# The scale of a ball point, by token instead of in all rows

### What does this kernel compute?

```python
def poincare_fully_connected(x, z, r, c):          # c = 1
    lam = 2 / (1 - c * sum(x * x, axis=-1))
    z_norm = max(norm(z, axis=0), 1e-15)
    inner = x @ (z / z_norm)
    v = 2 * z_norm * arcsinh(lam * inner * cosh(2 * r) - (lam - 1) * sinh(2 * r))
    w = sinh(v)
    return w / (1 + sqrt(1 + c * sum(w * w, axis=-1)))      # the scale of a point

# x: 16 sequences x 2048 tokens x 1024, 16 heads of 64
h = layernorm(x)
Q, K = poincare(h, z_q, b_q), poincare(h, z_k, b_k)
V = h @ w_v.T + b_v
att = softmax(Q K^T / 8) V                          # for each head
x = x + layernorm(att)
h = layernorm(x); prev = h shifted by one token
xr = mu_r * h + (1 - mu_r) * prev;  xk = mu_k * h + (1 - mu_k) * prev
out = sigmoid(xr @ W_r.T) * (relu(xk @ W_k.T) ** 2 @ W_v.T)
return x + layernorm(out)
```

### Which lines change?

Tails that run before attention keep their four passes (`sc_rows`, the code as it was). Those that run beside attention use `sc_cols`: thirty-two matmuls with the squares as the stationary operand and one column of ones as the moving one put the sums of 512 tokens into a PSUM tile of 128 rows by 4 columns, one number for each token. On that tile VectorE, a power on GpSimd and VectorE make the scale. VectorE multiplies the identity by each of the four columns, and a matmul of ones with the four diagonals brings the scale back into all partitions; it is copied from PSUM to SBUF as bf16, and the block is multiplied by it as before. The copy goes to VectorE while attention runs. The bank is given back after this copy; before, it was given back after the first of the four passes.

```diff
--- before.py
+++ after.py
@@ -144,7 +144,7 @@
         a = smc[:, j * NCH:(j + 1) * NCH]
         return a if i is None else a[:, i:i + 1]
 
-    C_LNHALF, C_MHALF = 0, 4
+    C_HALF, C_MHALF, C_LNHALF = 0, 4, 8
 
     ksl = [sb("ksl%d" % i, SEQ, BF16) for i in range(2)]
     qsl = [sb("qsl%d" % i, QB, BF16) for i in range(2)]
@@ -257,6 +257,7 @@
         tk_c.append(dma("y", lambda y, n=n: y.dma_start(
             out=smcol(n), in_=pp_in[n]), "c_" + n))
     tk_bv = dma("g", lambda g: g.dma_start(out=bv_row[:], in_=bv_in), "c2")
+    tk_cst = V(lambda v: v.memset(cst[:, C_HALF:C_HALF + 4], 0.5))
     tk_cst = V(lambda v: v.memset(cst[:, C_LNHALF:C_LNHALF + 1],
                                   float(np.log(0.5))))
     tk_cst = V(lambda v: v.memset(cst[:, C_MHALF:C_MHALF + 4], -0.5))
@@ -284,6 +285,7 @@
     bh = [sb("bh%d" % i, NCH * QB // 2, BF16, es_t, "right")
           for i in range(4)]
     a_sc = sb("a_sc", QB, F32, es_t, "right")
+    a_sc4 = sb("a_sc4", 4, F32, es_t, "right")
     a_scb = [sb("a_scb%d" % i, QB, BF16, es_t, "right") for i in range(2)]
 
     v_st = [sb("v_st%d" % i, 2 * D, BF16, es_a) for i in range(2)]
@@ -751,19 +753,8 @@
             un["tw"].append(V(lambda v: v.tensor_mul(hb[:], a, a), [t9],
                               1.22))
 
-    def a_tail(un, ahead, every):
-
-        s, b, which, wi = un["s"], un["b"], un["which"], un["wi"]
-        wt = w8[wi]
-        base = un["bh"]
-        tw = un["tw"]
-        while len(tw) < 2:
-            yield 0.5
-        yield p.till(*tw) + 0.5
-        bi = take_bank()
-        while bi is None:
-            yield 0.2
-            bi = take_bank()
+    def sc_rows(bi, base, tw, wi):
+
         tok = None
         for dc in range(NCH):
             while p.busy["t"] > p.now + 0.6:
@@ -800,11 +791,85 @@
             [q3, tk_cst, A["scb_free"][wi % 2]])
         A["sc_free"] = q4
         yield p.till(q4)
+        return q4
+
+    def sc_cols(bi, base, tw, wi):
+
+
+        tok = None
+        for tt in range(4):
+            while p.busy["t"] > p.now + 0.6:
+                yield pe_ready(0.6)
+            for dc in range(NCH):
+                at = (dc % 4) * QB + tt * 128
+                tok = T(lambda t, dc=dc, tt=tt, at=at: t.matmul(
+                    banks[bi][:, tt:tt + 1],
+                    bh[base + dc // 4][:, at:at + 128], ones_bf[:, 0:1],
+                    start=(dc == 0), stop=(dc == NCH - 1),
+                    skip_group_check=True), tw + [bank_free[bi]],
+                    1 if (tt == 3 and dc in (3, 7)) else 0, 0.065)
+                if tt == 3 and dc == 3:
+                    A["bh_free"][base] = tok
+            yield 0.0
+        A["bh_free"][base + 1] = tok
+        yield p.till(tok)
+        while A["sc_busy"]:
+            yield 0.2
+        A["sc_busy"] = True
+        scb = a_scb[wi % 2]
+        sc = a_sc4[:]
+        q1 = V(lambda v: v.tensor_scalar(
+            sc, banks[bi][:, 0:4], 0.25, 1.0, ALU.mult, ALU.add),
+            [tok, A.get("sc4_free")], 0.16)
+        q2 = G(lambda g: g.tensor_tensor(
+            sc, sc, cst[:, C_HALF:C_HALF + 4], ALU.pow), [q1, tk_cst])
+        yield p.till(q2)
+        q3 = V(lambda v: v.tensor_scalar(
+            sc, sc, 1.0, 2.0, ALU.add, ALU.mult), [q2], 0.16)
+        q3 = V(lambda v: v.reciprocal(sc, sc), [q3], 0.18)
+        yield from dve(0.4)
+        for tt in range(4):
+            q4 = V(lambda v, tt=tt: v.tensor_scalar(
+                scb[:, tt * 128:(tt + 1) * 128], ident_bf[:],
+                sc[:, tt:tt + 1], None, ALU.mult),
+                [q3, tk_c[0], A["scb_free"][wi % 2]], 0.2)
+        A["sc4_free"] = q4
+        yield p.till(q4)
+        q5 = T(lambda t: t.matmul(
+            banks[bi], ones_bf[:], scb[:], start=True, stop=True,
+            skip_group_check=True), [q4, tk_c[1]], 1)
+        yield p.till(q5)
+        if on_act(0.6, 0.69):
+            q6 = S(lambda s_: s_.activation(scb[:], banks[bi], AF.Identity),
+                   [q5, A["scb_free"][wi % 2]], 0.6)
+        else:
+            q6 = V(lambda v: v.tensor_copy(scb[:], banks[bi]),
+                   [q5, A["scb_free"][wi % 2]], 0.69)
+        give_bank(bi, q6)
+        yield p.till(q6)
+        return q6
+
+    def a_tail(un, ahead, every):
+
+        s, b, which, wi = un["s"], un["b"], un["which"], un["wi"]
+        wt = w8[wi]
+        base = un["bh"]
+        tw = un["tw"]
+        while len(tw) < 2:
+            yield 0.5
+        yield p.till(*tw) + 0.5
+        bi = take_bank()
+        while bi is None:
+            yield 0.2
+            bi = take_bank()
+        scale = sc_rows if alone["act"] else sc_cols
+        q6 = yield from scale(bi, base, tw, wi)
+        scb = a_scb[wi % 2]
         w3 = wt[:].rearrange("p (c t) -> p c t", c=NCH)
         yield from dve(0.4)
         fin = V(lambda v: v.tensor_tensor(
             w3, w3, scb[:].unsqueeze(1).broadcast_to([128, NCH, QB]),
-            ALU.mult), [q4], 2.3)
+            ALU.mult), [q6], 2.3)
         A["scb_free"][wi % 2] = fin
         A["sc_busy"] = False
         dst = s_k[s] if which == "k" else s_q[s]
```

### What did one profiled run look like?

How to read it: one execution, slowest core, us unless ns; L and a number is a source line. 1 busy time by engine, 2 the same in 40 slices (tenths; PEclk the granted TensorE clock), 3 DMA queues, 4 the chain that set the end, 5 groups by cost and what they waited for, 6 DMA issues and landing times.

```text
span 1723.7 us, 29795 instructions; the slowest of 8 cores (1709.8 to 1723.7 us)
## 1 busy us (share of the span) xinstructions
PE 1503.0 (87%) x11671; PEld 519.4 (30%) x11880; DVE 1122.3 (65%) x2128; ACT 1411.8 (82%) x1391; POOL 155.2 (9%) x233
## 2 busy tenths in 40 slices
PE   1469969999897999968899999999999999999974
PEld 0234423333232333312233233332322333222342
DVE  2798858887655556587288638637735745665586
ACT  1567859999999999998878998999898899899422
POOL 1101010000000000110021101001000100110001
PEclk9789989999999999969999999999999999999987
DMA  8764255553322221992545634534543442462012
GB/s 166 137 132 104 83 174 135 129 132 86 126 68 80 78 88 60 199 228 78 173 114 184 147 101 145 141 102 138 138 115 105 127 156 86 131 170 87 7 38 86
DMA packets 165047, 205.73 MB, mean 119 GB/s; under 512 B 109488, under 2 KB 118704, under 8 KB 164912
## 3 DMA queue, kind: packets, MB, share of 16 engines
q1 hardware_dynamic: 144736, 141.61, 31.6%
q0 software_dynamic: 20176, 62.20, 13.2%
HBM read 142.23 MB, written 49.28 MB: 111 GB/s over the span
## 4 chain that ended last, share of the span: by engine, by line
PE 72%; ACT 14%; DVE 5%; DMA 4%; issue 3%; SPq 0%; POOL 0%; DVEq 0%; another core or an unknown queue 0%; POOLq 0%; ACTq 0%
PE p_fil L517 27%; PE psc L893 15%; PE p_att L924 13%; ACT pt L909 9%; PE psc L517 5%; PE p_den L932 5%; DMA xn_fm<-xn_tm 2%; PE p_den L517 1%; PE p_att L517 1%; ACT w L741 1%; ACT bh L738 1%; ACT bh L701 1%; PE p_fil L771 1%; DMA s_k<-w 1%; DMA c_att<-s_att 1%
## 5 line engine op out<-in xcount | busy, mean ns | idle before, releaser
L909 ACT ACTIVATE pt<-psc 128x1024 bf16<-128x1024 f32 x1024 | 1019.8, 1030 | 138.8 <-PE psc L897 121.6
L893 PE MATMUL psc<-qsl,ksl 64*128 64x512 bf16 x1024 | 401.0, 394 | 50.8 <-ACT pt L909 35.6
L897 PE MATMUL psc<-qsl,ksl 64*128 64x512 bf16 x1024 | 402.1, 395 | 0.0
L924 PE MATMUL p_att<-pt,vsl 128*32 128x512 bf16 x4096 | 323.7, 393 | 28.5 <-ACT pt L909 21.2
L893 PEld LDWEIGHTS psc<-qsl,ksl 64*128 64x128 bf16 x1024 | 94.3, 93 | 470.7 <-issue 470.5
L932 PE MATMUL p_den<-pt,ones_bf 128*32 128x512 bf16 x2048 | 205.1, 389 | 0.0
L517 PE MATMUL p_fil<-xn_fm,w 128*128 128x512 bf16 x732 | 188.6, 390 | 5.1 <-issue 4.4
L517 PE MATMUL p_fil<-c_xk,w 128*128 128x512 bf16 (+1 forms) x433 | 114.0, 378 | 19.8 <-DVE c_xk L1239 12.6
L995 DVE CAST dsb<-p_den 128x512 bf16<-128x512 f32 x64 | 44.0, 688 | 123.3 <-PE p_den L932 123.0
L1113 POOL TENSOR_TENSOR c_sm<-c_sm,cst 128x1 f32<-128x1 f32 x96 | 65.0, 677 | 641.3 <-DVE c_sm L1111 619.6
L517 PE MATMUL p_fil<-w,c_ka 128*128 128x512 bf16 x374 | 104.4, 380 | 8.0 <-ACT pt L909 3.5
(11 more groups left out here) (182 smaller groups left out, 1880.4 us busy)
## 6 DMA issues: line engine op xcount, KB each, us to landing
ksl<-s_k SPq DMA_DIRECT2D x63, 512.0 KB, 4.6
vsl<-s_v SPq DMA_DIRECT2D x63, 512.0 KB, 5.1
xa<-x SPq DMA_DIRECT2D x32, 512.0 KB, 5.6
c_x<-x SPq DMA_DIRECT2D x32, 512.0 KB, 7.2
out<-c_x POOLq DMA_DIRECT2D x32, 512.0 KB, 3.2
s_k<-w POOLq DMA_DIRECT2D x8, 1024.0 KB, 5.4
s_v<-v_st POOLq DMA_DIRECT2D x16, 512.0 KB, 4.5
s_q<-w POOLq DMA_DIRECT2D x8, 1024.0 KB, 5.2
```

Of the source, the lines that this page charges most:

```text
L893: T(lambda t: t.matmul(reg[:, 0:512], ksl[sl][0:64, c * 128:(c + 1) * 128], qsl[sl][0:64, :], start=True, stop=True, skip_group_check=True ...
L897: tok = T(lambda t: t.matmul(reg[:, 512:1024], ksl[sl][64:128, c * 128:(c + 1) * 128], qsl[sl][64:128, :], start=True, stop=True, skip_gro ...
L909: B["exp"][g] = S(lambda s: s.activation(pt[g % NPT][:], psc[g % 2][:], AF.Exp, scale=0.125), [B["q"][g], B["pvg"].get(g - NPT, A["pt_free ...
L924: T(lambda t, c=c, g=g, k=k: t.matmul(p_att[k * 32:(k + 1) * 32, :], vsl[sl][:, c * 128 + k * 32:c * 128 + (k + 1) * 32], pt[g % NPT][:, ( ...
```

### How fast was the old version?

| | before |
|---|---|
| median of 3 runs | 1722.55 us (1722.21 to 1722.62) |
| the profiled execution | 1725.26 us, its slowest core's span 1723.7 us |
| TensorE busy | 1503.0 us (87%) |
| ScalarE busy | 1411.8 us (82%) |
| VectorE busy | 1122.3 us (65%) |
| GpSimd busy | 155.2 us (9%) |
| chain that ended last | PE 72%, ACT 14%, DVE 5%, DMA 4%, issue 3% |
| exponentials of the scores (L909) | 1024, mean 1030 ns, 1019.8 us busy |
| granted TensorE clock of the eight cores | 0.956 to 0.963 |

### Did it help?

The kernel needs nearly the same time, 0.33% less.

| | before | changed |
|---|---|---|
| median of all runs | 1723.13 us (20 runs) | 1718.99 us (20 runs) |
| ratio, with its 95% interval | 1 | 0.9967 (0.9954 to 0.9980) |
| the profiled execution: us, span of its slowest core | 1725.26, 1723.7 | 1717.01, 1715.5 |
| ScalarE instructions, busy us | 1391, 1411.8 | 1347, 1392.6 |
| VectorE busy us | 1122.3 | 1142.2 |

The change makes the kernel faster by 0.33%, some 5.7 us; the forecast was 12 us. Runs with one die at a lower clock than the other are in the medians and not in the ratio.

The account below looks back on a forecast made before the run. ScalarE was taken to set the pace beside attention; of 24 us freed, 9 us for filler left for the end and about 3 us for bank and order were deducted, leaving 12 us, so 1710.5 us, range 1698 to 1723.

Parts of the forecast that it names:

- ScalarE is the bound, and 24 us are freed: Beside attention ScalarE sets the pace; four passes fewer free 2.15 us in each of eleven tails, 24 us in all.
- TensorE gets lighter by 0.65 us a tail: In the tails, one-column matmuls and one wide one replace eight 512-wide ones, saving 0.65 us a tail, 7 us in all.
- The deduction of 3 us for the bank and a less apt order: Filler bank held through a longer chain of small steps, and a less apt order, take about 3 us off the gain.
- The 9 us of filler left for the end: Some 26 exponentials run sooner, leaving their filler matmuls for the end, where TensorE is full; 9 us of 24 lost.
- The way to the other side: The chain holds one of two filler banks, stalling TensorE about 2.5 us a tail; ends near 1730 us; slower 0.09.

### Why was the prediction right in sign and wrong in size?

**The main cause.** The kernel became faster because ScalarE, which sets the pace while attention and the tails share the chip, lost four passes in each of eleven tails; it became faster by 0.33% only, because most of that time was given back at the hand-over to the feed-forward layer: from 690 to 790 us ScalarE was busy 95.66 us in the kernel before and 75.06 us in the changed one. As the mean of the eight cores the changed kernel was 3.3 exponentials ahead by 675 us, beside the tail passes that it had done sooner, and level by 790 us (325.1 against 325.0). With the four passes put back as extra work and all else of the change kept, the kernel took 1.0000 (0.9987 to 1.0013) of the time before. With the load of the first feed-forward block reckoned at 18 us by the scheduler instead of 3, and the same change, it took 0.9882 (0.9868 to 0.9897) instead of 0.9967.

**ScalarE is the bound, and 24 us are freed: right.** By 675 us, with eight of the eleven tails through (17 of the 24 us by the forecast's 2.15 us a tail), the passes of the scale had taken 21.4 us less of ScalarE than in the kernel before (34.18 to 12.78 us), and its other passes were 18.1 us further, with three more exponentials begun. TensorE's busy share in the stage rose from 85.22 to 93.96 of 100 us.

**TensorE gets lighter by 0.65 us a tail: right for the columns, worth nothing that shows.** Thirty-two one-column matmuls took 0.94 us in a tail, as forecast. With the four passes put back as extra work the lighter matmuls stayed, with the longer chain around them, and the kernel gained nothing.

**The deduction of 3 us for the bank and a less apt order: this is the step that failed.** It was meant as a small cost spread over the tails. From 250 to 690 us the new chain cost TensorE little: its waits ahead of the diagonal matmul are 1.8 us in all. The cost came in one piece at the hand-over. The scheduler reckons 3 us for loading the attention output; it took 18.28 us from the first issue to the first landing, beside a weight load that GpSimd's queue had issued at 710.47 us and four 512 KB loads of x, with the DMA engines busy at a share of 1.08 from 720 to 735 us. VectorE stood 12.40 us before the statistics of that output, the tail's scale and the copies of attention's results stood behind it on VectorE, TensorE stood behind those (10.8 to 13.7 us on the eight cores), and ScalarE 8.9 to 11.9 us. In place of 3 us, 14.6 us were lost: that much came back with the load reckoned at 18 us. The kernel before had a late load too (11.3 us on the profiled core), but its tails were further back, VectorE spent the time on them, and the copies of attention's results stood ahead of the statistics: its first wait for the load was 0.8 us on the profiled core, 3.0 us on one other and none on six, and ScalarE never waited more than 1.9 us. What the change moved forward had been the cover of the transfer.

The Trainium skill, "Trainium Kernel Development and Optimization", section Key Constraints, states that transfers issued from the queues of SP, ACT and POOL all run on the same 16 DMA engines and interleave; the trace agrees, since the load from SP's queue took 18.28 us where the median of its kind in this kernel is 3.5 us, and for the first half of that time a weight load issued on POOL's at 710.47 us, 18.6 us to its landing, was under way. The Trainium skill, "PSUM — Partial Sum Buffer", section Engine vs sequencer instructions, calls the queues of ScalarE, VectorE and GpSimd strict FIFO and says that matmuls start and complete in program order; by that rule the stop passes from engine to engine, and the trace agrees: the scale, whose sums were ready near 727.6 us, ran at 741.21 us.

**It is not the new diagonal matmul alone.** When the one tail under way at the hand-over took its four ScalarE passes as before, TensorE still stood 12.45 us, now behind the copy of attention's sums, and the kernel took 0.9976 (0.9964 to 0.9988).

**The 9 us of filler left for the end: too large.** The forecast let only 15 of the 24 us arrive, since exponentials brought forward would leave filler behind. With the late load reckoned rightly some 20 us arrived: by 1000 us 17 more exponentials had run, at 1.12 us each 19 us, and by 900 us the filler of the feed-forward layer was ahead too (216 matmuls against 169 that the trace of before holds, in which a few per cent of the records are missing). In the forecast's sum that is some 24 - 4 - 14.6 us in place of 24 - 9 - 3: two errors of opposite sign, so that the forecast came as near as it did is in part luck. The 4 and the 14.6 are taken from one run whose order behind the hand-over is another one; that reckoning by itself, in the kernel before, cost 18 us (1.0103).

**The way to the other side** (the chain holds a filler bank and stalls TensorE by 2.5 us a tail, ending near 1730 us) did not come: TensorE was stalled once, not in each tail.

**What stays open.** How the 14.6 us between the two orders of the changed kernel divide. Without the stop, but with the last tail held back to a store at 815.15 us, the kernel took 1718.0 us; with the stop, but with the last tail stored at 808.44 us instead of 822.66, it took 1717.9 us; without the stop and with the last tail stored at 792.27 us, 1704.0 us. Both seem to be needed. As the mean of the cores the kernels without the stop are level by 840 us whether the last tail is held or not (373.6 and 372.0 exponentials), and the held one falls 8 behind by 1000 us; by which path the held tail costs that was not settled. A smaller hole ahead of this one, 7.8 us of VectorE before a transposed block of attention at 695.58 us, beside the first weight load, was not tried by itself.

### What carries over to other kernels?

When a change makes one stream of work earlier in a kernel whose order is fixed ahead, look at the next place where that stream ends: what it had been doing there may have covered a transfer. A load that is reckoned too short in a fixed order cost little here while other work stood in front of its first user, and stopped every engine behind it once that work was gone. So price the freed time in the stage, and then read the waits at the hand-over for the transfers whose landing time is longer than the order assumes. The true time in the scheduler is no remedy by itself: in the kernel before it made the last tail later and cost 18 us.

### What was not expected of the hardware?

A load of four 256 KB blocks landed 18.28 us after its first issue with the DMA share at 1.08, and the issue of its four parts alone held SP's queue 8.22 us; in the kernel before the four issues took 2.04 us. The median of all 28 such parts in the changed kernel, from issue to landing, is 3.5 us.

GpSimd's power on a tile of 128 x 4 took 1015 ns at least and 1024 ns in the median, against 550 ns on 128 x 1.

TensorE's granted clock went down in the hand-over of both kernels: from 735 to 750 us it was 0.50 in the kernel before, with TensorE busy 10.11 of 15 us, and 0.54 in the changed one with 4.00 of 15 us; score matmuls took 0.60 us in place of 0.39 us. Just before it fell TensorE was busy 2.67 of 5 us in the kernel before (730 to 735 us, granted 0.89) and 2.86 of 5 us in the changed one (715 to 720 us, still 1.00). With the load reckoned rightly it was 0.77 there. These are mixtures of the two levels, 1.2 and 2.4 GHz, and at 0.50 the lower one throughout.
